# Splitting an exponential pass, moving one product to VectorE, and casting on ScalarE in a two-layer kernel

## What was changed

`ev1` becomes two bodies, e^k first and then e^(u+k), with a token each. In `v1` the decay tile `EWB` is filled first, some `chain()` calls are gone, and a wait for the second body stands ahead of the denominator. The last product goes from GpSimd to VectorE. The last LayerNorm's statistics cast on ScalarE and square on GpSimd, instead of both on VectorE.

```diff
-                            stage_eng="vector",
+                            stage="v",
...
+                        if stage == "sg":
+                            k.dep(["scalar"], at=at or None)
+                            def csts(s, sb=sb, src=src):
+                                s.activation(sb[:, 0:512], src, AF.Copy)
+                                s.mark()
+                            k.S(csts)
+                            k.dep(["gpsimd"], at=at or None)
+                            def sqg(g, sb=sb, src=src):
+                                g.tensor_mul(sb[:, 512:1024], src, src)
+                                g.mark()
+                            k.G(sqg)
+                            k.dep(["tensor"], ["scalar", "gpsimd"])
...
-                def ev1(s, m=m, a=a, p=p):
+                def ev1a(s, m=m, a=a, p=p):
                     for nh in range(NHH):
                         s2 = slice(nh * 512, (nh + 1) * 512)
                         s.activation(EKBp[p][:, s2], PB[a + nh][:], AF.Exp)
+                    s.mark()
+                k.S(ev1a)
+                ek_tok = ("scalar", k.snap("scalar"))
+                def ev1b(s, m=m, a=a, p=p):
+                    for nh in range(NHH):
+                        s2 = slice(nh * 512, (nh + 1) * 512)
                         s.activation(EKUp[p][:, s2], PB[a + nh][:], AF.Exp,
                                      bias=SM[:, 56 + m:57 + m])
...
-                k.S(ev1)
-                ek_tok = ("scalar", k.snap("scalar"))
+                k.S(ev1b)
+                eku_tok = ("scalar", k.snap("scalar"))
...
                 k.dep(["vector"], at=tmax(ek_tok, tb_tok, prev(g1_done, 1)))
                 def v1(v, m=m, th=th, a=a, p=p):
+                    v.tensor_scalar(EWB[:], EX[0][:, 0:TH], 0.0,
+                                    DRV[:, 32 + m:33 + m], OP.mult, OP.add)
                     for nh in range(NHH):
...
                     v.wait("vector", k.ch["vector"].val)
-                    v.tensor_scalar(EWB[:], EX[0][:, 0:TH], 0.0,
-                                    DRV[:, 32 + m:33 + m], OP.mult, OP.add)
-                    v.chain()
                     ia = 0.0 if th == 0 else CARA[:, m:m + 1]
                     v.tensor_tensor_scan(ALPHA, EWB, EKV, ia,
                                          OP.mult, OP.add)
-                    v.chain()
...
                     if th == 0:
                         v.tensor_copy(CARA[:, m:m + 1], ALPHA[:, TH - 1:TH])
                         v.tensor_copy(CARB[:, m:m + 1], BETA[:, TH - 1:TH])
-                        v.chain()
...
-                    v.chain()
+                    v.wait("scalar", eku_tok[1])
                     v.tensor_add(DEN[:, 1:TH], EKUp[p][:, 1:TH],
                                  BETA[:, 0:TH - 1])
...
-                k.dep(["gpsimd"], at=at)
-                def grw(g, th=th, m=m):
-                    g.tensor_mul(rw_sl(th, m), NUM, DEN)
-                    tok = ("gpsimd", g.mark())
+                k.dep(["vector"], at=at)
+                def v2(v, th=th, m=m):
+                    v.tensor_mul(rw_sl(th, m), NUM, DEN)
+                    tok = ("vector", v.mark())
...
-                k.G(grw)
+                k.V(v2)
...
-            ln4_gate, EX[0], EX[1], qring,
+            ln4_gate, EX[0], EX[1], qring, stage="sg",
```

More of the change, by code:

```diff
@@ L394, in ln_stream_stats, with cst @@
                         at = tmax(slot_mm[si % 2], tok)
[L395 to L401, removed]
+                        if stage == "sg":
[10 more added lines that the diff above has]
+                            k.dep(["tensor"], ["scalar", "gpsimd"])
+                        else:
+                            k.dep(["vector"], at=at or None)
+                            def cst(v, sb=sb, src=src):
+                                v.tensor_copy(sb[:, 0:512], src)
+                                v.tensor_mul(sb[:, 512:1024], src, src)
+                                v.mark()
+                            k.V(cst)
+                            k.dep(["tensor"], ["vector"])
                         def mms(t, kk=kk, n=n, sb=sb, si=si):
```

## What the kernel has to compute

```python
# layer 1, per batch element
xk, xv, xr = blends of LN(x) with LN(x) shifted by one step
k = xk @ Wk.T ; v = xv @ Wv.T ; sr = sigmoid(xr @ Wr.T)
# wkv, written without the running maximum:
#   A[t] = w' A[t-1] + e^k[t] v[t]      B[t] = w' B[t-1] + e^k[t]
#   y[t] = (A[t-1] + e^(u+k[t]) v[t]) / (B[t-1] + e^(u+k[t]))
x = x + (sr * y) @ Wo.T
x = x + tanh(((LN(x) @ W1) @ A1) @ A2 + bias)
```

## The kernel as it stood

| what | before |
|---|---|
| time, median of 2 | 3124.39 us (3122.24 to 3126.53) |
| the profiled execution: its own time / span of its slowest core | 3146.14 us / 3144.6 us |
| busy in the span: PE / DVE / ACT / POOL | 1445.7 / 1450.3 / 547.3 / 246.4 us |
| ACT_TABLE_LOAD on ACT | 175 of them, 224.5 us, 1283 ns each |
| channel loop, `th` = 1: one `m` begins each | 21.35 us |
| channel loop, `th` = 0: one `m` begins each | 21.53 us |
| product of `grw` on POOL, 128x1024 | 2340 ns |
| addition on DVE, 128x1023 f32 | 1.23 us |
| last LayerNorm's statistics: first cast to last matmul | 2732.9 to 2795.8 us |
| there, on DVE for a tile of 128x512: cast / square | 0.43 / 0.69 us |

### One profiled run, no edit

How to read it: one execution, slowest core, us unless ns; L and a number is a source line. 1 busy time by engine, 2 the same in 40 slices (tenths; PEclk the granted TensorE clock), 3 DMA queues, 4 the chain that set the end, 5 groups by cost and what they waited for, 6 DMA issues and landing times.

```text
span 3144.6 us, 23071 instructions; the slowest of 8 cores (3096.9 to 3144.6 us)
## 1 busy us (share of the span) xinstructions
PE 1445.7 (46%) x7364; PEld 724.9 (23%) x7364; DVE 1450.3 (46%) x1749; ACT 547.3 (17%) x746; POOL 246.4 (8%) x140
## 2 busy tenths in 40 slices
PE   3054424030132068778787844045215645132996
PEld 0021100000111056555565530012102211000332
DVE  3866667888899920000000004754575511164222
ACT  0033320000111012332233300014204400000003
POOL 0300000303000000000000000311241000002000
PEclk9987765555565589988898975567658777555777
DMA  7223430510433310000000056110010033823006
GB/s 175 80 80 114 115 106 14 133 54 0 90 107 108 107 36 21 11 24 28 28 14 14 28 90 158 31 27 0 7 33 1 0 90 88 150 87 107 0 21 180
DMA packets 86037, 201.13 MB, mean 64 GB/s; under 512 B 13424, under 2 KB 29808, under 8 KB 83104
## 3 DMA queue, kind: packets, MB, share of 16 engines
q1 hardware_dynamic: 69168, 165.77, 18.4%
q0 software_dynamic: 14736, 19.20, 4.2%
q10 hardware_dynamic: 2016, 14.68, 1.3%
HBM read 178.97 MB, written 39.85 MB: 70 GB/s over the span
## 4 chain that ended last, share of the span: by engine, by line
DVE 37%; PE 23%; DMA 20%; ACT 9%; issue 7%; POOL 2%; SPq 1%; DVEq 1%; ACTq 0%; POOLq 0%
PE PB L38 23%; DVE SC L38 14%; DVE X L38 10%; DMA E<-SP 6%; DVE E L38 5%; DMA SC<-SP 5%; ACT L38 4%; DVE XB L38 3%; DMA AT<-SP 3%; DVE H L38 3%; ACT SC L38 2%; ACT X L38 2%; DVE MX L38 2%; DVE AT L38 2%; DMA E<-WPRT 2%
## 5 line engine op out<-in xcount | busy, mean ns | idle before, releaser
L38 ACT ACT_TABLE_LOAD x175 | 224.5, 1283 | 2583.2 <-PE PB L38 1252.1
L38 PE MATMUL PB<-XB,X 128*128 128x256 bf16 (+1 forms) x2304 | 369.1, 311 | 312.0 <-DVE X L38 121.2
L38 PE MATMUL PB<-E,H 128*128 128x256 bf16 (+1 forms) x2176 | 286.1, 292 | 203.0 <-DVE H L38 135.3
L38 DVE TENSOR_SCALAR SC<-PB,QS,SMT 128x256 f32<-128x256 f32 x64 | 34.8, 544 | 705.6 <-PE PB L38 492.2
L38 PE MATMUL PB<-XB,H 128*128 128x512 bf16 x896 | 229.1, 414 | 266.0 <-DVE X L38 158.5
L38 PEld LDWEIGHTS PB<-XB,X 128*128 128x128 bf16 x2304 | 220.4, 104 | 422.2 <-issue 372.1
L38 PE MATMUL PB<-X,H 128*128 128x512 bf16 x512 | 145.5, 454 | 325.3 <-DVE ABACK L38 112.6
L38 PE MATMUL PB<-SC,ONESB 128*128 128x512 bf16 x320 | 161.9, 609 | 282.4 <-DVE SC L38 254.7
L38 PEld LDWEIGHTS PB<-E,H 128*128 128x128 bf16 x2176 | 214.5, 101 | 266.3 <-issue 231.5
L38 PEld LDWEIGHTS PB<-XB,H 128*128 128x128 bf16 x896 | 90.1, 105 | 405.5 <-issue 328.1
L38 PEld LDWEIGHTS PB<-X,H 128*128 128x128 bf16 x512 | 56.6, 113 | 414.5 <-issue 376.8
(11 more groups left out here) (129 smaller groups left out, 1873.7 us busy)
## 6 DMA issues: line engine op xcount, KB each, us to landing
AT<-WFCT SPq DMA_DIRECT2D x32, 512.0 KB, 4.5
E<-WFCT SPq DMA_DIRECT2D x32, 512.0 KB, 4.7
AT<-WPRT SPq DMA_DIRECT2D x32, 512.0 KB, 3.4
E<-WPRT SPq DMA_DIRECT2D x32, 512.0 KB, 3.4
AT<-SP SPq DMA_DIRECT2D x32, 512.0 KB, 3.6
E<-SP SPq DMA_DIRECT2D x32, 512.0 KB, 3.7
E<-SP SPq DMA_DIRECT2D x56, 256.0 KB, 5.5
X<-XT SPq DMA_DIRECT2D x2, 4096.0 KB, 31.7
```

Of the source, the lines that this page charges most:

```text
L38: ins = f(*args, **kw)
```

## Measured

Run time went up by 0.57%.

The changed kernel takes 3148.58 us (median of 23 runs), the kernel before 3127.19 us (median of 22 runs beside it). The ratio is 1.0057, with a 95% interval of 1.0042 to 1.0073: 13 to 23 us more, 18 us in the middle. Some executions of either kernel (7 of these 23, 1 of these 22), with one die at a lower clock, took 3183 to 3199 us, which the ratio leaves out and the medians don't; in the profiled execution of the changed kernel too, cores 4 to 7 had a granted clock of 0.71 against 0.73 on cores 0 to 3, so the span of its slowest core, 3169.4 us, says little of the change.

What follows compares the result with a forecast made beforehand. ScalarE and VectorE, taking turns in the channel loop, were taken to bound it, TensorE and GpSimd not. Loop +15, product -10 and last LayerNorm +16 summed to +21 us: 3145 us, range 3122 to 3166.

Steps and rivals of the forecast that it cites:

- The split costs 1.5 us a block: Channel loop, ScalarE: splitting `ev1` adds a table load of 1.28 us with 0.19 us of idle, 1.5 us for each `m`.
- The split buys no earlier start: Channel loop: `v1` on VectorE still waits for `ev2`, which stands last on ScalarE, so the split starts nothing sooner.
- Fewer self-waits give 0.55 us a block: Channel loop: three or four fewer `chain()` calls, each leaving 0.11 us and some overlap unused, give about 0.55 us.
- The product on VectorE is free, and frees GpSimd for the blends, -9 us, with -1 us more at the end: Last product falls into VectorE's wait for `ev2`; GpSimd's blend tiles come earlier: -9 us after `th` 0, -1 us ending `th` 1.
- Cast and square on ScalarE and GpSimd make the last LayerNorm 16 us longer: Last LayerNorm: a ScalarE tile costs about 2.1 us against 1.1 us on VectorE; 2 us for each of eight rounds, +16 us.
- The other side: Rival: loads hide behind waits, removing 24 us from the loop, some 10 us from the LayerNorm; about 3111 us; no separate chance.

## Looking back

### Why the forecast of a slightly slower kernel held

The main cause of the slowdown is table loads on ScalarE. The compiled program puts an ACT_TABLE_LOAD of 1.28 us at the start of each ScalarE body here, an Exp body right behind an Exp body too. The change adds 48 such bodies, and the loads go from 175 to 223. The counts follow the bodies in the other kernels too: 207 with the Exps in one body again, 191 with the 32 casts of the last LayerNorm back on VectorE, 207 with two casts in each body. Sixteen of the added loads stand on the path of the channel loop. With the two halves of the exponential pass in one body again, and nothing else undone, the kernel took 3120.55 us, and a block 20.8 us instead of 22.2 us. Against the kernel before, it has a ratio of 0.9985 (0.996 to 1.001), where the change has 1.0057: the 16 loads cost 16 x 1.47 = 23.5 us by the trace and 0.72% or 22.5 us by the ratios. The last LayerNorm adds some 13 us; 8.8 us of them go away when the casts, with the other 32 loads, go back to VectorE. How these 8.8 us divide between the load (1.28 us) and the slower Copy (0.63 us against 0.43 us) isn't shown. The gains, about 10 us in the loop and 11 us at the blends, give back a little over half of that.

The Trainium skill, ScalarE activation tables: per-element evaluation and per-set limits, section Table sets in the compiler and the runtime, says: "The back end places the table loads per block". If a body is such a block, a split costs a load, and the counts here agree: 223 with the split, 207 without it. The Trainium skill, ScalarE: Activation LUTs, section What ACT_TABLE_LOAD costs, gives 1283 ns for the load and about 1380 ns more for a drain at a switch to another set. The load agrees (1283 ns). The drain doesn't show: the load begins 0.07 to 0.19 us behind the activation before it, and the whole price of one more load is 1.5 us a block. No run here shows whether a switch to a truly different set would cost more.

Point by point:

- **The split costs 1.5 us a block.** Right: 1.47 us in the first half and 1.51 us in the second, measured by undoing it alone.
- **The split buys no earlier start, as VectorE still waits for the exponentials of r, which come last on ScalarE.** Right. VectorE had e^k 5.4 us before it started `v1`, its body of product, scans and sums (2402.32 to 2407.69 on core 4). With that wait moved down to the instruction that reads e^-r, the kernel took 3061.11 us and a block 17.1 us. That is the largest single effect of this study, 2.8% by the ratios (1.0057 to 0.978). It is the gain of the moved wait in the kernel with the split; the wait wasn't moved in a kernel without it.
- **Fewer self-waits give 0.55 us a block.** About right. A block got 0.73 us longer in the first half and 0.91 us in the second while the load cost 1.47 and 1.51 us, so 0.74 and 0.60 us were given back; the first half loses four self-waits, the second three. In the timelines `v1` got shorter by 0.80 us (11.57 to 10.77) and 0.61 us (11.39 to 10.78). The decay tile also went to the front of `v1`, and no run separates the two.
- **The product on VectorE is free, and frees GpSimd for the blends, -9 us, with -1 us more at the end.** Right in mechanism, a little short in size: 6.7 us between the last block of the first half and the first blend, and 4.4 us in the blends, 11.1 us, against 9. With the product back on GpSimd, these were 6.3 and 4.7 us longer, and a block changed by 0.05 us at most. The -1 us at the end of the second half isn't confirmed: that stretch is 15.5 us with the product on either engine.
- **Cast and square on ScalarE and GpSimd make the last LayerNorm 16 us longer.** Measured 13.8 us in the profiled runs (63.0 to 76.8), 12.9 us by undoing it alone (63.9). The forecast added 2 us in each of eight rounds of the two slots; 13.8 us are 1.7 us a round. It laid all of this on the table load and the Copy on ScalarE, which is too simple: with only the cast back on VectorE the stage took 68.0 us, so ScalarE accounts for 8.8 us and the square on GpSimd, with the meeting of two engines, for about 4 us. With two casts in a body, so half the loads, but both staging tiles needed before a body starts, it took 72.2 us.
- **The other side: the loads hide behind waits, 3111 us.** This didn't happen. In the loop the three Exp bodies run back to back on ScalarE and VectorE starts behind the last of them, so each load delays it; two loads are hidden only once VectorE stops waiting for the last body. In the last LayerNorm TensorE waits for the Copy, and the load stands in front of it.

The sum was +15 - 10 + 16 = +21 us, at 3145 us. The measured difference is 13 to 23 us, 18 us in the middle. The terms by the trace, for 16 blocks: about +13 for the loop, -11 for the gap and the blends, +13.8 for the LayerNorm, together 16 us. Each term came out 1 to 2 us below its forecast, so these errors add up to 5 us and don't cancel. That the time of 3145 us fell so close to 3148.58 us is in part luck: it started from a median of 3124.39 us, and the kernel before took 3127.19 us beside the changed one.

### What to carry to other kernels

Before a body is split to signal sooner, look at what its consumer waits for last: a token that comes early is worth nothing while the consumer also waits, at its start, for a later piece of work on the same in-order engine. Put each wait in front of the instruction that reads the data. And count the bodies on ScalarE: where the trace shows a table load at the start of every body, each boundary on the path costs about 1.5 us, so instructions are better grouped in one body with a mark for each, where the buffers for all of them are free in time. With two casts grouped in the last LayerNorm the statistics gained only 4.6 us, as ScalarE then waited 1.98 us for both of its staging tiles.

When work leaves an engine that seemed idle, see what stood behind it in that engine's queue. A product of 2.34 us on GpSimd, waited for by nobody in the loop, held back two tiles of the next stage; putting it back there made two stretches 11.0 us longer.

### What the runs showed of the hardware

- A table load needs little quiet around it: it began 0.18 to 0.19 us after the last activation, and 0.07 us after it between the two Exp bodies of the split (2402.32 to 2402.39).
- GpSimd and VectorE slowed each other more than I had allowed for. A blend of 128x1023 took 3.44 us beside a GpSimd product and 1.27 us without; a carry fix of one column took 2.29 us beside one and 0.15 us without. A square of 128x512 on GpSimd took 1.30 us beside VectorE's casts and 1.04 us alone, and a cast beside it 1.08 us instead of 0.43 us. In these rows the instruction that began first kept its time and the other one was held up: an addition on VectorE that began 0.02 us before two GpSimd products took its usual 1.22 us, and the two products 5.88 us, against 4.84 us beside an idle VectorE (the changed kernel, core 0, at 2071.74).
- The same square was quicker on GpSimd than the trace of before suggested: 1.04 us with one operand read twice, against 1.26 to 1.77 us for GpSimd's instructions on two different tiles of that size, 1.52 us most often. No run shows how much of the difference is the second tile and how much is work of VectorE beside it.
